# Edge features turned by VectorE in blocks of 32 instead of by TensorE, in a graph layer on one core

## The diff under test

The transposes of all whole chunks leave TensorE, and ScalarE's copy of them goes too. VectorE turns each chunk in one instruction in 32 x 32 blocks, two chunks ahead; so that such blocks put the features on the right partitions, SyncE loads a chunk in four DMAs whose runs are 32 floats (128 bytes) instead of 2 KB. The last, short chunk keeps the old way. Of the picks there are 370 instead of 353: all chunks have two but `c % 35 == 3` and six late ones. SyncE's single rows serve every 14th chunk instead of every 10th, in steps of 8 or 12. GpSimd issues 1,166 gathers instead of 1,177.

```diff
+    LATE_CHUNKS = [172, 178, 182, 186, 190, 193]
-    ROWS_EVERY = 10
-    ROW_ENDS = [16, 28, 44, 56, 72, 84, 100, 112, 128]
+    ROWS_EVERY = 14
+    ROW_ENDS = [12, 20, 32, 40, 52, 60, 72, 80, 92, 100, 112, 120, 128]
...
-        return [TILES - 1] if c % 7 == 3 else [TILES - 2, TILES - 1]
+        return [TILES - 1] if c % 35 == 3 or c in LATE_CHUNKS else [TILES - 2, TILES - 1]
...
-    edge_runs = edge_attr[0:NC * CHUNK, :].rearrange("(c p j) d -> c p (j d)", p=P, j=TILES)
+    B = 32
+    edge_quarters = edge_attr[0:NC * CHUNK, :].rearrange("(c i k s) (h f) -> c s h i k f", i=B, k=CHUNK // (2 * B),
+                                                         s=2, f=B)
...
-                    sp.wait_ge(s_edges_T, c - EDGE_SLOTS + 1)
+                    sp.wait_ge(s_edges_turned, c - EDGE_SLOTS + 1)
                 if c < NC:
-                    sp.dma_start(edges[u][:, :], edge_runs[c]).then_inc(s_edges_loaded[u], 16)
+                    for s in range(2):
+                        for h0 in range(2):
+                            quarter = edges[u][(2 * s + h0) * B:(2 * s + h0 + 1) * B, :]
+                            sp.dma_start(quarter.rearrange("i (k f) -> i k f", f=B),
+                                         edge_quarters[c, s, h0]).then_inc(s_edges_loaded[u], 16)
...
+            def turn_edges(c):
+                dve.wait_ge(s_edges_loaded[c % EDGE_SLOTS], loaded_by(c))
+                if c >= SLOTS:
+                    dve.wait_ge(s_summed, c - SLOTS + 1)
+                turned = edges_T[c % SLOTS][:, :].rearrange("p (q i a) -> p a q i", q=PAIRS, i=B)
+                nc.vector.transpose(turned, edges[c % EDGE_SLOTS][:, :].rearrange("p (a q f) -> p a q f", q=PAIRS, f=B)
+                                    ).then_inc(s_edges_turned, 1)
...
+                    if c + 2 < NC:
+                        turn_edges(c + 2)
                     for k in picks_of[c + 2]:
                         compare_src(c + 2, k)
...
-                pe.wait_ge(s_edges_T_copied, c + 1)
+                if c < NC:
+                    pe.wait_ge(s_edges_turned, c + 1)
+                else:
+                    pe.wait_ge(s_edges_T_copied, 1)
...
-                    if turn is not None and r < PAIRS:
-                        transpose_pair(turn, r)
```

More of the change, by code:

```diff
@@ L112, in loaded_by @@
     def loaded_by(c):
-        return sum(16 if d < NC else 32 for d in range(c % EDGE_SLOTS, c + 1, EDGE_SLOTS))
-    edge_runs = edge_attr[0:NC * CHUNK, :].rearrange("(c p j) d -> c p (j d)", p=P, j=TILES)
+        return sum(64 if d < NC else 32 for d in range(c % EDGE_SLOTS, c + 1, EDGE_SLOTS))
+    B = 32
+    edge_quarters = edge_attr[0:NC * CHUNK, :].rearrange("(c i k s) (h f) -> c s h i k f", i=B, k=CHUNK // (2 * B),
+                                                         s=2, f=B)
     def first_chunks(edge_values):
@@ L289, in gnn_residual_layernorm_kernel @@
         s_edges_T = sem("s_edges_T")
+        s_edges_turned = sem("s_edges_turned")
         s_edges_T_copied = sem("s_edges_T_copied")
@@ L562, in copy_edges_T @@
                 pairs = PAIRS if c < NC else TQ
-                act.wait_ge(s_edges_T, c + 1)
+                act.wait_ge(s_edges_T, 1)
                 nc.scalar.copy(edges_T[c % SLOTS][:, 0:pairs * P], p_edges_T[:, 0:pairs * P]
@@ L604, in _ @@
             pairs_T = x_pairs_T[:, 0:NFULL // 2 * W].rearrange("p (q w) -> p q w", w=W)
-            copy_edges_T(0)
             copy_x_rows_T(0)
@@ L610, in _ @@
                     spread_src(c + SPREADS)
-                if c < NC:
-                    copy_edges_T(c + 1)
+                if c == NC - 1:
+                    copy_edges_T(NC)
                 if c + 1 < X:
@@ L870, in chunks @@
                 dve.wait_ge(s_dst_last_loaded, 2 * 16)
+                turn_edges(0)
+                turn_edges(1)
                 for c in range(NC + 1):
@@ L1105, in early_block, with pick @@
                     last.then_inc(s_early, 1)
-            def pick(k, turn=None, group=None):
+            def pick(k, group=None):
                 if k == 0:
@@ L1154, in chunks @@
             def chunks(windows):
-                transpose_edges(0)
                 transpose_x_rows(0)
@@ L1160, in chunks @@
                         windows(c - 1)
-                    if c < NC and not picks_of[c + 1]:
-                        transpose_edges(c + 1)
+                    if c == NC - 1:
+                        transpose_edges(NC)
                     if c + 1 < X:
@@ L1167, in chunks @@
                     for k in picks_of[c + 1]:
-                        pick(k, c + 1 if k == picks_of[c + 1][0] else None,
-                             early_chunks[c] if windows is one_window and c in early_chunks
+                        pick(k, early_chunks[c] if windows is one_window and c in early_chunks
                              and k == picks_of[c + 1][-1] else None)
@@ L1174, in chunks @@
                 pe.wait_ge(s_masked, len(picks))
-                pe.wait_ge(s_edges_T_copied, NC + 1)
+                pe.wait_ge(s_edges_T_copied, 1)
                 start_update(0, 4)
```

## The program it belongs to

```python
# x (6250, 64); edge_attr (200000, 64); src, dst: 200000 node numbers, dst sorted
features = x[src]
M_in = concatenate([features, edge_attr], axis=1)
Y = relu(M_in @ M_W.T + M_b)                # one message an edge
Z = segment_sum(Y, dst, num_segments=6250)
U_in = concatenate([x, Z], axis=1)
x = layernorm(x + relu(U_in @ U_W.T + U_b))
```

## Baseline

| | |
|---|---|
| time, median of 3 (lowest to highest) | 1511.18 us (1511.14 to 1511.37) |
| the profiled execution: its time, its span | 1512.44 us, 1510.6 us |
| busy: PE, PEld, DVE, ACT, POOL | 1478.2, 1391.9, 1243.6, 243.9, 1119.1 us |
| picks on VectorE (353): compare, mask, sum | 414.9, 218.4, 201.3 us |
| transposes of edges on TensorE, 782: busy | 210.6 us |
| matmuls of picks on TensorE, 5,648: busy | 1145.3 us |
| ScalarE's copies of turned edges, 196: busy | 114.9 us |
| DMA queues of SyncE (q1), GpSimd (q0), ScalarE (q10): share of 16 engines | 13.4%, 14.5%, 7.0% |
| last gather of GpSimd starts at | 1475.7 us |

### One profiled run, no edit

The page is one execution under the profiler, slowest core; times in us unless marked ns, Lnnn a source line. Parts: engine busy times, 40 slices in busy tenths (PEclk is TensorE's granted clock), DMA queues, the critical chain, the costliest instruction groups (busy, mean ns, idle before and its releaser), DMA issues.

```text
span 1510.6 us, 42485 instructions
## 1 busy us (share of the span) xinstructions
PE 1478.2 (98%) x11427; PEld 1391.9 (92%) x11427; DVE 1243.6 (82%) x2150; ACT 243.9 (16%) x464; POOL 1119.1 (74%) x1193
## 2 busy tenths in 40 slices
PE   5899999999999999999999999999999999999997
PEld 4799999999999999999999999999999999999996
DVE  6788888888788888878888888888788888889886
ACT  4221111111111111111111111111111111111111
POOL 6777777777777777777777777777777777777772
PEclk9999999999999999999999999999999999999999
DMA  8433333333333333333333333333333333333322
GB/s 184 98 75 81 79 81 79 82 78 80 79 80 80 79 83 79 81 80 86 74 86 79 80 81 79 80 83 77 80 81 83 83 76 80 77 79 79 75 70 47
DMA packets 128198, 123.63 MB, mean 82 GB/s; under 512 B 59066, under 2 KB 83790, under 8 KB 127956
## 3 DMA queue, kind: packets, MB, share of 16 engines
q0 software_dynamic: 37664, 38.63, 14.5%
q1 hardware_dynamic: 57762, 56.79, 13.4%
q10 hardware_dynamic: 32530, 25.46, 7.0%
HBM read 117.36 MB, written 3.40 MB: 80 GB/s over the span
## 4 chain that ended last, share of the span: by engine, by line
PE 97%; DVE 2%; DMA 0%; issue 0%; ACT 0%; SPq 0%; DVEq 0%; POOL 0%
PE p_pick L1117 69%; PE p_messages L1082 11%; PE p_messages L1129 8%; PE p_edges_T L1059 6%; DMA u_stage<-in_L_gnn_U_W_dram 0%; PE p_bc L1102 0%; DVE XZ L759 0%; PE p_messages L1016 0%; PE p_edges_T L1027 0%; PE p_messages L1087 0%; DVE most L689 0%; DVE least L688 0%; DVE Y_parts L746 0%; PE p_bc L1027 0%; PE p_bc L1136 0%
## 5 line engine op out<-in xcount | busy, mean ns | idle before, releaser
L442 POOL DMA_INDIRECT gathered<-Y_rows,src_all x1134 | 1070.3, 944 | 346.0 <-issue 341.1
L1117 PE MATMUL p_pick<-Y_parts,onehot_src 128*128 128x384 f32 (+1 forms) x5648 | 1145.3, 355 | 0.0
L1117 PEld LDWEIGHTS p_pick<-Y_parts,onehot_src 128*128 128x128 f32 x5648 | 938.7, 189 | 51.5
L832 DVE TENSOR_TENSOR onehot_src<-src_spread,p_dve 128x1024 fp32r<-128x1024 int32 x353 | 414.9, 1214 | 0.0
L792 DVE TENSOR_TENSOR masked<-p_pick,layer_mask 128x448 f32<-128x448 f32 x353 | 218.4, 620 | 210.4 <-PE p_pick L1117 205.9
L564 ACT COPY edges_T<-p_edges_T 128x512 f32<-128x512 f32 x196 | 114.9, 586 | 1223.7 <-PE p_edges_T L1059 1098.4
L1059 PE MATMUL p_edges_T<-ident,edges 128*128 128x128 f32 x782 | 210.6, 273 | 2.3 <-issue 2.3
L1082 PE MATMUL p_messages<-w_edges,edges_T 128*128 128x128 f32 x1564 | 207.5, 276 | 1.7 <-ACT edges_T L564 1.7
L1082 PEld LDWEIGHTS p_messages<-w_edges,edges_T 128*128 128x128 f32 x1564 | 202.0, 192 | 3.0 <-issue 1.8
L801 DVE TENSOR_REDUCE gathered<-masked 128x64 f32<-128x448 f32 x353 | 201.3, 608 | 0.0
L774 DVE SCALAR_TENSOR_TENSOR onehot<-p_dve,base,dst_all 128x576 f32<-128x576 f32 x195 | 157.4, 807 | 1.1 <-issue 1.0
(11 more groups left out here) (134 smaller groups left out, 192.4 us busy)
## 6 DMA issues: line engine op xcount, KB each, us to landing
edges<-in_edge_attr_dram SPq DMA_DIRECT2D x195, 256.0 KB
row_tile<-Y_rows SPq DMA_DIRECT2D x2304, 0.2 KB
slow_tile<-Y_rows ACTq DMA_DIRECT2D x1920, 0.2 KB
src_spread<-codes ACTq DMA_DIRECT2D x163, 128.0 KB
gathered<-Y_rows,src_all POOLq DMA_INDIRECT x1134
src_spread<-codes ACTq DMA_DIRECT2D x27, 64.0 KB
Y_rows<-Y SPq DMA_DIRECT2D x6, 256.0 KB
out_dram<-Y SPq DMA_DIRECT2D x6, 256.0 KB
```

The costliest lines, as they stand in the source:

```text
L442: nc.gpsimd.indirect_dma_start(out=gathered[c % G][0:parts, j * D:(j + 1) * D], out_offset=None, in_=table, in_offset=bass.IndirectOffsetO ...
L832: nc.vector.tensor_tensor(onehot_src[k % SRC_SLOTS][:, :, :], sources.unsqueeze(1).to_broadcast([P, CLASSES, P]), p_class_node.unsqueeze(2 ...
L1117: last = nc.tensor.matmul(p_pick[k % 2][:, 0:blocks * D], onehot_src[k % SRC_SLOTS][:, r, :], Y_parts[:, part, r:NW:CLASSES, :], start=(r ...
```

## Measured

Slower: a run takes 1.1% more time than it did.

| | before | after |
|---|---|---|
| time, median (lowest to highest) | 1511.18 us (1510.74 to 1511.49) | 1528.14 us (1523.11 to 1530.04) |
| the profiled execution's span | 1510.6 us | 1528.2 us |
| busy: PE, DVE, ACT | 1478.2, 1243.6, 243.9 us | 1454.1, 1445.8, 147.9 us |
| last gather of GpSimd starts at | 1475.7 us | 1476.5 us |

The changed kernel takes 1.0106 times as long (95% interval 1.009 to 1.0123): 17 us more, where 25 us less were forecast.

A forecast was written before the change was run, and what follows sets the result against it. TensorE was taken to bound the chunk loop: 86 us of transposes off and 48 us of picks added put its end near 1473 us. About 10 us for GpSimd and 3 for stalls gave 1486 us, range 1471 to 1524.

The forecast's parts named there:

- TensorE's gain: TensorE's chunk loop: 780 transposes removed save 86 us, 17 added picks cost 48 us, so it ends 38 us earlier.
- GpSimd's share: GpSimd's gathers: 11 fewer move its end by only 14 us, so about 10 us were charged against TensorE's gain.
- 3 to stalls: VectorE filled to about 7.3 of some 7.4 us a chunk, almost no slack: 3 us added for stalls.
- The turn on VectorE: VectorE's new transpose of 512 elements a partition, priced like an addition at 698 ns: 0.6 to 0.7 us.
- SyncE: left out of the sum: Edge loads in 2,048 short runs a chunk instead of 128: DMA engines, at share 0.35, expected to keep up.
- The strongest way to be slower: Turn of 1.1 us or short runs delaying edges: VectorE paces at about 7.8 us, ending near 1530; slower overall 0.25.

## Afterwards

### Why the prediction was wrong

The forecast was 1486 us (1471 to 1524), faster by 25; measured were 1528.14, slower by 17. The main cause is that the change overfilled two engines: VectorE, whose turn of a chunk's edges (the new transpose) took 1093 ns, and SyncE, whose four edge DMAs a chunk stand beside its single rows. With SyncE's 128 single-row DMAs for a chunk that has them, and the reading of their row numbers, replaced by one DMA, the time fell by 22 us to 1506.18; with, beside that, the turn writing its elements without a step, it fell by another 18 us to 1487.69. Either cure alone left 1506 to 1514 us.

- **TensorE's gain: right.** Four transposes a chunk off the chain, 17 picks more: a two-pick chunk (1,024 edges, two of its eight tiles of rows picked by TensorE) was to fall from 7.87 us by four times 0.11. It is 7.42 us in the changed kernel's chain and 7.41 in the kernel with both cures (one DMA for the rows, a turn that writes without a step).
- **GpSimd's share: not shown, so the total is partly luck.** The kernel with both cures took 1487.69 us, within 2 us of the forecast. But the forecast had 1473 us for TensorE alone and charged 10 more to GpSimd and 3 to stalls. In that kernel GpSimd's last gather starts at 1461.8 us, 14 us earlier than before, as reckoned, yet VectorE's additions of the fetched rows show no wait for a gather. What TensorE lost there came after 1100 us, some 10 us of waits, 7.6 of them for VectorE's masking of the picks. What made VectorE late there was not run by itself, and whether GpSimd would hold a faster TensorE stays open.
- **The turn on VectorE: mis-sized.** "The new turn reads and writes 512 elements a partition, like the addition at 698 ns [...], so I put it at 0.6 to 0.7 us." The count was the right yardstick only for writes side by side: with those alone changed, the turn took 705 ns. The change writes with a step of 16 bytes and took 1093 ns. With that, VectorE runs back to back at 7.48 us a two-pick chunk, more than TensorE's 7.42, and has no slack for any wait. (VectorE's 6.5 us a chunk before the change, from which the forecast started, fit a two-pick chunk; 332 us over the 53 or 54 chunks in 400 us are 6.2. With the turn at 705 ns and the single rows taken away VectorE was busy 383 to 384 of 400 us, so there was some slack.) With the single rows of SyncE taken away and the turn as it is, the kernel took 1506.18 us, a ratio of 0.9969 to before: on its own this miss eats most of the gain, but makes nothing slower.
- **SyncE: left out of the sum.** "With the DMA engines at a share of 0.35 [...] I expect them to keep up." They did, at 0.44 to 0.46, and with the single rows taken away the same short runs made no turn wait. The step looked at the wrong resource: what ran out was SyncE's time to issue. A DMA of 512 short runs took it 0.63 us against 0.36 for the 128 long runs of a whole chunk, and there are four, 2.6 us a chunk; the single rows stayed beside them. SyncE needed 7.66 us a chunk from 692 to 799 us. That turned a small gain into the loss: with each chunk's edges in one DMA of long runs again, and the single rows and the slow turn kept, the kernel took 1506.82 us.
- **The strongest way to be slower: its time was met, its mechanism half.** It had a turn of 1.1 us pace every chunk at about 7.8 us and end near 1530. The turn came at 1.09, but by itself VectorE's pace is 7.48 and the time 1506; the other 22 us came through SyncE, so the time was met in part by luck. It also named short runs that delay the edges: the edges were late, but through SyncE's issuing, not through their transfer.

The Trainium skill bears on the turn in "Vector Engine (DVE) Microarchitecture Reference", section "Measured stream behaviour on trn2": a port keeps its full rate only while its elements come in runs of at least two address-adjacent 4-byte words that start on an 8-byte boundary; a destination that hopped 4 KiB at every element measured 1.71 ns a column, one that stepped 24 words at every element 2.50 to 2.51, all contiguous 1.054. The trace agrees in direction and about in size: with only half of each chunk turned (256 elements a partition, the same step of 4 words) the turn took 632 ns, with the whole 1093, so 256 elements more cost 1.8 ns each. No run here tried pairs or a third step, so that the pairing itself is the reason is the Trainium skill's statement and not shown.

### What to carry to other kernels

When work moves to another engine, price it by its access pattern, not by its element count: here the step of the write was 388 of 1093 ns. When a transfer is cut into more DMAs or shorter runs, add up the issuing engine's time a period, beside the DMA engines' share, against the new pace and not the old one. Where three engines run within about 3% of each other (7.42, 7.48 and 7.66 us a chunk here), each can hold the loop in its own stretch: taking the step out of the turn alone saved 15 us, taking the single rows off SyncE alone 22, both 40. So undo the suspects singly and together, and read the pace stretch by stretch.

### What the runs showed of the hardware

- VectorE's 32 x 32 transpose of 128x512 f32 took 705 ns with contiguous writes and 1093 ns with writes 16 bytes apart, under the same reads.
- SyncE's issue of one DMA took 0.23 us for one row of 256 bytes (one every 0.41 us in a group of them), 0.36 us for 128 runs of 2 KB and 0.63 us for 512 runs of 128 bytes.
- The packets of SyncE's queue rose from 57,762 to 439,221 for about the same bytes, and their share of the 16 DMA engines only from 13.4% to 23.8%; 1,024 edges in 2,048 runs a chunk of 7.4 us were no limit, once SyncE's single rows were one DMA.
- GpSimd's gathers had a mean of 944 ns before and after, with VectorE at 98% of a window and with the short runs in flight.
